# Many-head attention and sorted experts on one core: mean squares on ScalarE, projections a head earlier, roots ahead of the scatters, last gathers in pairs

## The chip, the cores and the metric

The kernel runs on one core of a Trainium2 chip. The metric is device microseconds (us) from the start to the end of one launch; less is better. The engines are PE (TensorE, matmuls), DVE (VectorE), ACT (ScalarE), POOL (GpSimd) and SP (SyncE, which here only issues DMAs). Each runs its own instruction stream in order and waits on semaphores.

## The reference, cut to what matters

32 sequences of 256 tokens with 128 features pass through four blocks, each followed by a layer norm:

```python
x = _layernorm(x + _L0_attn_ref(x, WQ, WK, WV))       # one head, causal: stage "sha"
x = _layernorm(x + _L0_ffn_ref(x, ...))               # stages "gqa" and "moe"
x = _layernorm(x + _L1_attn_ref(x, Wq, Wk, Wv, Wo))   # 16 heads of 8, pairs turned: stage "mha"
x = _layernorm(x + _L1_ffn_ref(x, ...))               # two layers of windowed attention + FFN

def _L0_ffn_ref(x, ...):
    h = rmsnorm(x, ln1_w)                 # x / sqrt(mean(x*x) + 1e-6) * weight
    q, k, v = (h @ W + b for W, b in ...) # 16 query heads and 4 key/value heads of 8
    q = rmsnorm(apply_rope(q), qn_w); k = rmsnorm(apply_rope(k), kn_w)
    out = softmax(causal(q @ k.T / sqrt(8))) @ v
    x = x + (out * sigmoid(out @ Wg + bg)) @ Wo + bo
    h2 = rmsnorm(x, ln2_w)
    top1 = argmax(h2 @ Wr + br)           # one of 8 experts for each token
    y = expert[top1](h2)                  # (u1 * sigmoid(u2)) @ W2 + b2, with u = h2 @ W1 + b1
    return x + y
```

## The kernel before, in words

The activations stay in SBUF, as 64 tiles of 128 tokens. The stages follow each other with a barrier between them.

**Many-head attention** (`many_head_attention`) is called twice: `gated=True` is the stage gqa (causal, 16 query and 4 key heads, root mean squares, a gate), `gated=False` the stage mha. It is a pipeline over the 32 sequences, written out by hand. In one `step(s)` PE makes the scores of sequence s head by head (h = 0 to 15, `both_scores`, L495 to L532): the scores `ps_s`, of which DVE takes each row's maximum (`maximum`, L905/L906 in gqa, L908 in mha), and, for a head that lies LAG heads back, the transposed scores `ps_st` with the maxima subtracted (`m_t`), which ACT turns into `probs` by Exp (L717). `weigh_values` (L548) multiplies four heads' `probs` with the values `v_ext`. PE's scores of head h wait for DVE's maximum of head h-2 and for ACT's Exp of the head before the last.

Between the heads stand the pieces of the neighbouring sequences. Those of the next one are in `begin(s + 1, slot)`, where slot is the head after which the piece runs: on PE `turn_x` (slot 0, L467) and `project_qkv` (slot 2, L473, into `front`), on ACT `take_x` (L650), on DVE `take_qkv` (slot 2, L834/L836 or L840/L841, `front` to `qk` and `v_ext`) and then the rotation. In mha the rotation's first multiply by the cosines (L877) ends slot 2; the bf16 pieces of the turned rows (`copy_highs` on ACT, L436; `round_keys`, `copy_mid` on DVE) follow in slots 8 to 10, and PE turns them in slots 11 to 13. `x_squares` (L820, gqa only) makes the mean squares of the next sequence on DVE at the start of a step, POOL makes the root `x_rms` from them (L739), and `take_qkv` multiplies by it. Those of the sequence two back are its outputs: `turn_outputs` (PE after head 4, L559), `normalise` (DVE, L917), `turn_attn`/`take_attn` (after head 5), `project_out` (after head 9). `take_m` (ACT, L663) copies `m_t`. The steps run as five written-out ones and a hardware loop of 9 iterations of 3 steps (L119), on every engine.

**The sorted experts** (`mixture_of_experts`, stage moe) sort the tokens by expert. The 64 tiles are 4 parts of 4 groups of 4 tiles (PARTS, PER, GROUP; group k of part q = k // 4). For each group DVE makes mean squares (`squares`, L1409), POOL the root `rms` (`x_norm`, L1342 and L1344), DVE the scaled rows (`scale_h`, L1420), PE the router's logits; DVE chooses (`choose`) and, when a part is complete, counts out a slot for each token (`assign`, L1445 to L1488). POOL then scatters the part's 16 tiles into sorted order in DRAM (`scatter(q)`, 16 indirect DMAs, L1354); SP loads them (`moe_xs`), PE turns them (L1216) and applies each tile's expert (L1228, L1237), with DVE's `gate_hidden` (L1494) between. Each part is 23 sorted tiles (n). After them POOL gathers the results back group by group (`gather`, 4 DMAs, L1365), DVE adds them (`add_back`, L1501), POOL makes the layer norm's root (`layer_norm`, L1372), DVE ends it (`normalise`). POOL's queue, in order, was:

```python
            for q in range(2):
                for k in range(q * PER, (q + 1) * PER):
                    x_norm(k)
                for k in range(q * PER, (q + 1) * PER):
                    start_sum(k)
                scatter(q)
```

and after that, for each part, roots and sums of the part two ahead, gathers of the part before, `layer_norm`, `scatter(q + 2)`.

Of the kernel before, what the change touches and what calls it, by code (L numbers as in the profile page):

```python
# [14 lines left out]
P = 128  # L15
# [337 lines left out]
def many_head_attention(nc, n_seq, x_res, out_res, consts, w, gated, ahead=()):  # L353
# [7 lines left out]
    scale = float(HD) ** -0.5  # L361
    with ExitStack() as stack:
# [33 lines left out]
        sq = room.sb("sq", [P, D])  # L396
# [26 lines left out]


# [37 lines left out]
        def _(pe):  # L462
# [117 lines left out]
            def begin(s, slot, after_attend, after_finish):  # L580
# [19 lines left out]
            def step(s, do_scores, attend, finish, do_front):  # L600
                for h in range(HEADS):
# [26 lines left out]
                    if finish:  # L628
                        if h == 4:
                            turn_outputs(s - 2, do_front)  # L630
                        if h == 5:
                            turn_attn(s - 2)
# [13 lines left out]
        def _(act):  # L646
# [26 lines left out]

            def begin(s, slot):
                if slot == 0:
                    take_x(s)
# [4 lines left out]
                if slot == 8:  # L681
                    copy_highs(s, q_rows, (0, 1, 2), "q_high_ready")
                if slot == 9:
# [22 lines left out]
            def step(s, do_scores, attend, finish, do_front):  # L706
                if do_front:
                    begin(s + 1, 0)
                for h in range(HEADS):
# [9 lines left out]
                    if attend and h == 0:  # L719
                        take_m(s - 1)  # L720
                    if finish:
                        if h == 2:
                            take_outputs(s - 2)
                        if h == 5:
# [88 lines left out]
        def _(dve):  # L813
            cos, sin = consts["cos"], consts["sin"]

            def x_squares(s):
                dve.wait_ge(x_loaded[s.slot], s.turn * 16 + 16)
                for t in range(TILES):
                    x = x_in[s.slot][:, t, :]
                    last = dve.tensor_tensor_reduce(sq[:, :], x, x, 1.0 / D, 0.0, ALU.mult, ALU.add, x_ms[:, t:t + 1])  # L820
                    dve.drain()
                last.then_inc(sem["x_ms_ready"], 1)

            def take_qkv(s):
# [47 lines left out]
            def begin(s, slot):  # L872
                if slot == 2:
                    take_qkv(s)
                    if not gated:
# [6 lines left out]
                if slot == 8:  # L882
                    round_keys(s)
                if slot == 9:
                    copy_mid(s, q_rows, rest_q, (5,), "q")
                if slot == 10:
# [111 lines left out]
            if gated:  # L998
                x_squares(Step(0, 0))
# [75 lines left out]
def mixture_of_experts(nc, n_groups, x_res, x1_res, consts, w, rows_in, rows_out, scattered, gathered):  # L1075
# [5 lines left out]
    PER = n_groups // PARTS  # L1081
    T = PER * GROUP
# [5 lines left out]
    with ExitStack() as stack:  # L1088
# [14 lines left out]
        sq = room.sb("sq", [P, D])  # L1103
        ms = [room.sb(f"ms{r}", [P, GROUP]) for r in range(2)]
        ms_eps = room.sb("ms_eps", [P, GROUP])
        rms = [room.sb(f"rms{r}", [P, GROUP]) for r in range(2)]
# [183 lines left out]
        def _(act):  # L1290
# [28 lines left out]

            for k in range(2 * PER):  # L1320
                take_h(k)
            last_n = PARTS * TILES_C - 1
# [15 lines left out]
        def _(pool):  # L1338
            def x_norm(k):
                pool.drain()  # L1340
                pool.wait_ge(sem["ms_ready"], k + 1)
                pool.tensor_tensor(ms_eps[:, :], ms[k % 2][:, :], eps_rms[:, 0:GROUP], ALU.add)  # L1342
                pool.drain()
                pool.tensor_tensor(rms[k % 2][:, :], ms_eps[:, :], neg_half[:, 0:GROUP], ALU.pow)\  # L1344
                    .then_inc(sem["rms_ready"], 1)
# [57 lines left out]
        def _(dve):  # L1403
            def squares(k):
                if k >= 2:
                    dve.wait_ge(sem["rms_ready"], k - 1)
# [1212 lines left out]
```

## Time and profile before

| | us |
|---|---|
| time before, median of 3 runs | 4067.61 (4066.99 to 4078.36) |
| the profiled execution's own time | 4068.39 |
| its span | 4066.4 |
| busy in the span: PE, DVE, ACT, POOL | 3269.7, 2891.4, 1931.8, 1705.4 |
| stage sha, gqa, moe, mha | 172, 832, 413, 773 |
| the two windowed layers | 1876 |

The span is the profiled stretch of the core; the profiled time is 2.0 us more. The stages' bounds (172, 1004, 1417 and 2190 us after the start) are read from the tile names in the time-ordered view. Idle time stands in brackets ahead of an instruction, with what ended it.

### The profile page before, as it was taken

Reading aid. Unit: us, or ns where it says so; the run is one execution under the profiler, and the core shown is the slowest. Engines: PE = TensorE matmul, PEld = TensorE weight load, DVE = VectorE, ACT = ScalarE, POOL = GpSimd, SP = SyncE. Lnnn points to the kernel's source line nnn. Section 1 sums busy time; section 2 is a strip of 40 time slices with the busy share of each in tenths; the row PEclk is TensorE's granted clock in tenths of the full one; section 3 lists DMA queues with packets and bytes.
Section 4 is the critical chain, followed back from the end, with each engine's and each line's share of the span. In section 5 each row is a group of like instructions: output and inputs, shape, how many; then the busy total and the mean of one; then the engine's idle time right before and its main releaser. Section 6 shows DMA issues by size and latency. Waiting matters only on the chain. (4 is left out here: it accounts for less than half of the span.)

```text
span 4066.4 us, 100338 instructions
## 1 busy us (share of the span) xinstructions
PE 3269.7 (80%) x35658; PEld 2056.8 (51%) x35677; DVE 2891.4 (71%) x7309; ACT 1931.8 (48%) x3774; POOL 1705.4 (42%) x1604
## 2 busy tenths in 40 slices
PE   6688888888367578888886888888887888888878
PEld 5445454454245344444443655555544555555644
DVE  6777677675434467777775888888645888888757
ACT  4445555554033246666664555555423455555422
POOL 1233333331435433333233656565423666565534
PEclk9889999999588889999998999999988999999989
DMA  2300000000012200000000010101011100101011
GB/s 80 102 29 6 6 6 6 6 4 1 29 49 69 70 13 7 5 6 5 6 2 21 22 26 21 26 21 25 14 42 28 27 22 21 26 21 26 18 36 48
DMA packets 171519, 101.57 MB, mean 25 GB/s; under 512 B 81306, under 2 KB 154572, under 8 KB 171340
## 3 DMA queue, kind: packets, MB, share of 16 engines
q1 hardware_dynamic: 167244, 91.02, 8.7%
q0 software_dynamic: 4096, 8.40, 0.7%
q8 instruction: 84, 1.38, 0.1%
q14 instruction: 95, 0.78, 0.1%
HBM read 34.23 MB, written 20.45 MB: 13 GB/s over the span
## 5 line engine op out<-in xcount | busy, mean ns | idle before, releaser
L2275 POOL TENSOR_TENSOR win_swapped<-win_raw,win_w_sin 128x512 f32<-128x512 f32 x256 | 380.1, 1506 | 467.5 <-ACT win_raw L2195 467.5
L1996 PE MATMUL win_bank<-win_w_w_qkv,win_h_t 128*128 128x512 f32 x768 | 393.5, 636 | 3.6 <-ACT win_h_t L2188 2.0
L908 DVE TENSOR_REDUCE mha_neg_top<-mha_ps_s 128x2 f32<-128x512 f32 x512 | 341.4, 685 | 62.9 <-PE mha_ps_s L517 59.3
L717 ACT ACTIVATE mha_probs<-mha_ps_st 128x512 f32<-128x512 f32 x512 | 293.3, 600 | 180.9 <-PE mha_ps_st L523 180.9
L717 ACT ACTIVATE gqa_probs<-gqa_ps_st 128x384 f32<-128x384 f32 x512 | 251.5, 491 | 258.6 <-PE gqa_ps_st L532 255.7
L2287 POOL TENSOR_TENSOR win_turned<-win_turned,win_swapped 128x1024 f32<-128x1024 f32 x128 | 352.6, 2755 | 21.4 <-issue 10.6
L2320 DVE TENSOR_TENSOR win_scaled<-win_turned,win_inv_norm 128x1024 f32<-128x1024 f32 x128 | 289.2, 2259 | 23.2 <-issue 22.9
L2195 ACT COPY win_raw<-win_bank 128x512 f32<-128x512 f32 x256 | 149.5, 585 | 189.9 <-PE win_bank L1996 177.7
L2266 DVE TENSOR_TENSOR win_turned<-win_raw,win_w_cos 128x1024 f32<-128x1024 f32 x64 | 200.0, 3126 | 37.0 <-ACT win_raw L2195 27.1
L905 DVE TENSOR_REDUCE gqa_neg_top<-gqa_ps_s 128x1 f32<-128x128 f32 x512 | 146.4, 286 | 103.6 <-PE gqa_ps_s L528 93.5
L906 DVE TENSOR_REDUCE gqa_neg_top<-gqa_ps_s 128x1 f32<-128x256 f32 x512 | 211.6, 413 | 0.1
L513 PE MATMUL mha_ps_s<-mha_k_t,mha_q_t 64*128 64x256 bf16 x512 | 147.8, 290 | 73.2 <-DVE mha_neg_top L908 45.4
L2214 ACT COPY win_qk_t<-win_bank 128x512 f32<-128x512 f32 x256 | 138.0, 589 | 126.0 <-PE win_bank L2002 126.0
L2328 DVE TENSOR_REDUCE win_neg_top<-win_ps_s 128x4 f32<-128x512 f32 x256 | 165.1, 687 | 45.8 <-PE win_ps_s L2019 37.4
L1996 PEld LDWEIGHTS win_bank<-win_w_w_qkv,win_h_t 128*128 128x128 f32 x768 | 123.1, 192 | 144.0 <-ACT win_raw L2195 80.7
L2266 POOL TENSOR_TENSOR win_turned<-win_raw,win_w_cos 128x1024 f32<-128x1024 f32 x64 | 151.8, 2372 | 98.3 <-DVE win_scaled L2320 98.3
L2002 PE MATMUL win_bank<-net_ident,win_scaled 128*128 128x128 f32 x1024 | 142.3, 283 | 60.0 <-DVE net_x_res L2354 42.0
L2056 PEld LDWEIGHTS win_ps_o<-win_v_ext,win_probs 128*64 128x64 f32 x4096 | 141.0, 138 | 96.6 <-issue 69.1
L2230 ACT ACTIVATE win_probs<-win_ps_t 128x512 f32<-128x512 f32 x256 | 138.9, 594 | 101.9 <-PE win_ps_t L2044 101.9
L2056 PE MATMUL win_ps_o<-win_v_ext,win_probs 128*64 128x65 f32 x4096 | 176.2, 229 | 13.1 <-DVE win_attn L2348 12.2
L511 PE MATMUL gqa_ps_s<-gqa_k_t,gqa_q_t 64*128 64x128 bf16 x512 | 117.6, 230 | 84.6 <-DVE gqa_neg_top L906 72.3
L2207 ACT COPY win_v_ext<-win_bank 128x512 f32<-128x512 f32 x128 | 74.7, 586 | 197.5 <-PE win_bank L1996 109.8
(352 smaller groups left out, 9632.7 us busy)
## 6 DMA issues: line engine op xcount, KB each, us to landing
win_v_ext<-win_v_ext SPq DMA_DIRECT2D x64, 260.0 KB, 3.4
win_v_ext<-win_v_ext SPq DMA_DIRECT2D x64, 130.0 KB, 3.3
moe_rows_in<-in_const_zeros SPq DMA_DIRECT2D x20, 256.0 KB
moe_xs<-moe_rows_in SPq DMA_DIRECT2D x20, 256.0 KB, 3.0
moe_rows_out<-moe_y SPq DMA_DIRECT2D x20, 256.0 KB
sha_x_in<-in_x SPq DMA_DIRECT2D x32, 128.0 KB, 2.2
net_x_res<-in_x SPq DMA_DIRECT2D x32, 128.0 KB, 2.2
gqa_x_in<-net_x_res SPq DMA_DIRECT2D x32, 128.0 KB, 2.0
```

The costliest lines, as they stand in the source:

```text
L513: pe.matmul(out[:, 0:S], q[:, 0:P], k[:, :], start=True, stop=True)
L717: act.activation(probs[:, (u ^ 1) % 8, 0:n_cols], ps_st[u % 2][:, 0:n_cols], ACT.Exp, scale=scale)\
L906: last = dve.tensor_reduce(neg_top[:, 1, h:h + 1], ps_s[h % 2][:, P:3 * P], AX_X, ALU.max, negate=True)
L908: last = dve.tensor_reduce(neg_top[:, :, h:h + 1], ps_s[h % 2][:, :].rearrange("p (t c) -> p t c", t=TILES), AX_X, ALU.max, negate=True)
L1996: pe.matmul(bank[t][:, :], h_t[:, t * P:(t + 1) * P], w_qkv[:, c, :], start=True, stop=True).then_inc(sem[done], 1)
L2056: last = pe.matmul(ps_o[group % 2][rows_of(p), at:at + VW], probs[h // 4][:, h % 4, blocks_of(b, 1)], v_ext[s.slot][:, b, h, :], start=Tru ...
L2195: act.copy(raw[c][:, t * LH:(t + 1) * LH, :], bank[t][:, :].rearrange("p (h d) -> p h d", d=LD)).then_inc(sem[f"{kind}_raw"], 1)
L2266: return eng.tensor_tensor(by_tile(turned[c]), by_tile(raw[c]), cos[c][:, :, :].unsqueeze(2).broadcast_to([P, TILES, LH, LD]), ALU.mult)
L2275: pool.tensor_tensor(b[:, :, :, a:a + LD // 2], x[:, :, :, other:other + LD // 2], sin[c][:, :, a:a + LD // 2].unsqueeze(2).broadcast_to(h ...
L2287: pool.tensor_tensor(turned[c][:, :, :], turned[c][:, :, :], swapped[c][:, :, :], ALU.add)\
L2320: dve.tensor_tensor(scaled[c][:, :, :], turned[c][:, :, :], inv_norm[:, c, :].unsqueeze(2).broadcast_to([P, TILES * LH, LD]), ALU.mult)\
L2328: dve.tensor_reduce(top[:, g, r, :, :], ps_s[r][:, :].rearrange("p (u t c) -> p u t c", u=2, t=TILES), AX_X, ALU.max, negate=True).then_in ...
```

## The change

It touches only the two functions above.

- gqa: the mean squares go from DVE to ACT, as two Square activations with an accumulated sum each, ahead of `take_x`.
- both attention stages: PE's `project_qkv` goes from slot 2 to slot 1, DVE's `take_qkv` keeps slot 2 and gets a wait on PE's `weigh_values` of the sequence whose `v_ext` it overwrites (from the fourth sequence on); ACT's `take_m` goes ahead of head 0's Exp.
- mha: the multiply by the cosines goes from the end of slot 2 to slot 3; the bf16 copies go two slots ahead on ACT and one on DVE; `turn_attn`/`take_attn` go from head 5 to head 6.
- moe: the mean squares go from DVE to ACT, a part at a time; POOL makes the roots of parts 0 and 1 before anything else and those of parts 2 and 3 right behind `scatter(0)` and `scatter(1)`; in the last part two gathers lie ahead of each layer norm.

```diff
@@ many_head_attention: PE begin, PE step, ACT
-                if slot == 2:
+                if slot == 1:
                     if after_attend:
                         pe.wait_ge(sem["mt_copied"], (s - 1).n)
                     project_qkv(s)
...
+            def x_squares(s):
+                act.wait_ge(x_loaded[s.slot], s.turn * 16 + 16)
+                if not (isinstance(s.n, int) and s.n == 0):
+                    act.wait_ge(sem["x_rms_ready"], s.n)
+                for t in range(TILES):
+                    last = act.activation(sq[:, t, :], x_in[s.slot][:, t, :], ACT.Square, scale=root_mean,
+                                          accum_out=x_ms[:, t:t + 1])
+                last.then_inc(sem["x_ms_ready"], 1)
...
                 if do_front:
                     begin(s + 1, 0)
+                if attend:
+                    take_m(s - 1)
...
-                    if attend and h == 0:
-                        take_m(s - 1)
@@ DVE take_qkv
                     dve.wait_ge(sem["qkv_done"], s.n * 2 + (t + 1))
+                    if t == 0 and not (isinstance(s.n, int) and s.n < 3):
+                        dve.wait_ge(sem["pv_done"], (s - 2).n * QUADS)
@@ DVE begin and step
                 if slot == 2:
                     take_qkv(s)
+                if slot == 3:
                     if not gated:
...
-                if do_front and gated:
-                    x_squares(s + 1)
@@ mixture_of_experts: ACT
+            def squares(q):
+                if q > 0:
+                    act.wait_ge(sem["ms_ready"], q * PER)
+                for k in range(q * PER, (q + 1) * PER):
+                    for t in range(GROUP):
+                        i = k % PER * GROUP + t
+                        last = act.activation(sq[:, i, :], group_tile(x1_res, k, t), ACT.Square,
+                                              scale=root_mean, accum_out=ms[:, q, i:i + 1])
+                    last.then_inc(sem["ms_ready"], 1)
+
+            squares(0)
             for k in range(2 * PER):
                 take_h(k)
+                if k % 2 == 1 and k // 2 + 1 < PARTS:
+                    squares(k // 2 + 1)
@@ POOL
+            x_norm(0)
+            x_norm(1)
             for q in range(2):
-                for k in range(q * PER, (q + 1) * PER):
-                    x_norm(k)
                 for k in range(q * PER, (q + 1) * PER):
                     start_sum(k)
                 scatter(q)
+                x_norm(q + 2)
             for q in range(PARTS):
                 for g in range(PER):
                     if q + 2 < PARTS:
-                        x_norm((q + 2) * PER + g)
                         start_sum((q + 2) * PER + g)
...
                 gather((PARTS - 1) * PER + g)
-                if g >= 1:
-                    layer_norm((PARTS - 1) * PER + g - 1)
+                if g >= 2:
+                    layer_norm((PARTS - 1) * PER + g - 2)
+            layer_norm(n_groups - 2)
             layer_norm(n_groups - 1)
```

In what follows the changed kernel's lines are some 3 to 20 higher. POOL's queue in moe, around the first scatter; ahead of the sums (L1348) stand four pairs of L1342 and L1344, of which the last is shown. Before:

```order
L1342 TENSOR_TENSOR moe_ms_eps<-moe_ms,net_rms_eps 128x4 [waits moe_ms_ready]
L1344 TENSOR_TENSOR moe_rms<-moe_ms_eps,net_neg_half 128x4
L1348 TENSOR_TENSOR net_x_res<-net_x_res 128x512 x4
L1354 DMA moe_rows_in<-moe_h,moe_slot 2944x128 [waits moe_slots_ready]
L1354 DMA moe_rows_in<-moe_h,moe_slot 2944x128 x15
L1342 TENSOR_TENSOR moe_ms_eps<-moe_ms,net_rms_eps 128x4 [waits moe_ms_ready]
L1344 TENSOR_TENSOR moe_rms<-moe_ms_eps,net_neg_half 128x4
L1342 TENSOR_TENSOR moe_ms_eps<-moe_ms,net_rms_eps 128x4 [waits moe_ms_ready]
```

and of the change (`x_norm` now L1362/L1364, the sums L1368, the scatter L1374), where eight such pairs stand ahead of the sums:

```order
L1362 TENSOR_TENSOR moe_ms_eps<-moe_ms,net_rms_eps 128x4 [waits moe_ms_ready]
L1364 TENSOR_TENSOR moe_rms<-moe_ms_eps,net_neg_half 128x4
L1368 TENSOR_TENSOR net_x_res<-net_x_res 128x512 x4
L1374 DMA moe_rows_in<-moe_h,moe_slot 2944x128 [waits moe_slots_ready]
L1374 DMA moe_rows_in<-moe_h,moe_slot 2944x128 x15
L1362 TENSOR_TENSOR moe_ms_eps<-moe_ms,net_rms_eps 128x4 [waits moe_ms_ready]
L1364 TENSOR_TENSOR moe_rms<-moe_ms_eps,net_neg_half 128x4
L1362 TENSOR_TENSOR moe_ms_eps<-moe_ms,net_rms_eps 128x4 [waits moe_ms_ready]
```

The four roots of part 1 now stand ahead of the scatter of part 0, and those of part 2 behind it.

PE's queue in the loop of gqa, from the mask that ends head 2's scores to head 3's first scores, before:

```order
L532 MATMUL gqa_ps_st<-net_mask_kq,net_ident_bf 128x2x128
L537 REGISTER_ALU
L548 MATMUL gqa_ps_pv<-gqa_probs,gqa_v_ext 32x256 [waits gqa_exp_done]
L548 MATMUL gqa_ps_pv<-gqa_probs,gqa_v_ext 32x256 x3
L548 MATMUL gqa_ps_pv<-gqa_probs,gqa_v_ext 32x128 x4
L471 REGISTER_ALU [waits gqa_mt_copied]
L473 MATMUL gqa_front<-net_gqa_qkv,gqa_x_t 128x224 [waits gqa_xt_copied]
L473 MATMUL gqa_front<-net_gqa_qkv,gqa_x_t 128x224
L608 REGISTER_ALU
L511 MATMUL gqa_ps_s<-gqa_k_t,gqa_q_t 128x128 [waits gqa_exp_done,gqa_max_done]
```

and of the change, from the mask that ends head 1's scores to head 2's first scores (`project_qkv` is L476, the scores L514 to L535):

```order
L531 MATMUL gqa_ps_s<-net_mask_qk,net_ident_bf 128x2x128
L535 MATMUL gqa_ps_st<-net_mask_kq,net_ident_bf 128x2x128
L474 REGISTER_ALU [waits gqa_mt_copied]
L476 MATMUL gqa_front<-net_gqa_qkv,gqa_x_t 128x224 [waits gqa_xt_copied]
L476 MATMUL gqa_front<-net_gqa_qkv,gqa_x_t 128x224
L611 REGISTER_ALU
L616 ISA [waits gqa_mt_copied,gqa_max_done]
L514 MATMUL gqa_ps_s<-gqa_k_t,gqa_q_t 128x128 [waits gqa_exp_done]
```

The two projections stood behind head 2's scores and `weigh_values`; now they stand right behind head 1's, and head 2's scores behind them.

DVE's queue in the loop of mha, from head 2's maximum on, before:

```order
L908 TENSOR_REDUCE mha_neg_top<-mha_ps_s 128x2 [waits mha_s_done]
L829 ISA
L840 COPY mha_qk<-mha_front 128x256 [waits mha_qkv_done]
L841 COPY mha_v_ext<-mha_front 128x16x8
L829 REGISTER_ALU
L840 COPY mha_qk<-mha_front 128x256 [waits mha_qkv_done]
L841 COPY mha_v_ext<-mha_front 128x16x8
L877 TENSOR_TENSOR mha_turned<-mha_qk,mha_rope_cos 128x512
L903 REGISTER_ALU
L908 TENSOR_REDUCE mha_neg_top<-mha_ps_s 128x2 [waits mha_s_done]
```

and of the change (`maximum` is L917, `take_qkv` L848/L849, the cosines L886):

```order
L917 TENSOR_REDUCE mha_neg_top<-mha_ps_s 128x2 [waits mha_s_done]
L835 ISA
L837 ISA [waits mha_qkv_done]
L848 COPY mha_qk<-mha_front 128x256 [waits mha_pv_done]
L849 COPY mha_v_ext<-mha_front 128x16x8
L835 REGISTER_ALU
L848 COPY mha_qk<-mha_front 128x256 [waits mha_qkv_done]
L849 COPY mha_v_ext<-mha_front 128x16x8
L912 REGISTER_ALU
L917 TENSOR_REDUCE mha_neg_top<-mha_ps_s 128x2 [waits mha_s_done]
L886 TENSOR_TENSOR mha_turned<-mha_qk,mha_rope_cos 128x512
```

The multiply by the cosines has moved behind head 3's maximum, and the first copy waits for `pv_done` too.

## Rows read from the trace of the kernel before

**Rows 1.** Busy time of each engine by stage (times x instructions)

```profile
core 0: us, PE busy (x) PEld busy (x) DVE busy (x) ACT busy (x) POOL busy (x), PEclk, DMA share, GB/s
172.00:1004.00 832.00, 704.96 (x7676) 401.98 (x7676) 575.83 (x2157) 438.30 (x960) 259.80 (x416) 0.94 0.06 17
1004.00:1417.00 413.00, 234.89 (x1198) 164.55 (x1217) 174.94 (x683) 102.67 (x250) 184.86 (x209) 0.76 0.18 50
1417.00:2190.00 773.00, 627.99 (x6848) 352.12 (x6848) 571.98 (x1304) 453.65 (x897) 227.24 (x320) 0.92 0.02 8
```

**Rows 2.** Waits, moe: waiting engine <- releaser: us, times, longest

```profile
DVE moe_h L1420 <- POOL moe_rms L1344: 62.9, 3, 21.3
```

**Rows 3.** In time, moe, POOL: part 0's scatter, and part 2's first DMA

```profile
1044.80 1.22 POOL L1354 DMA_INDIRECT moe_rows_in<-moe_h,moe_slot  x1 [12.69 <-DVEq L1488]
...
1063.99 0.96 POOL L1354 DMA_INDIRECT moe_rows_in<-moe_h,moe_slot  x1 [0.30 <-issue]
1067.01 0.20 POOL L1342 TENSOR_TENSOR moe_ms_eps<-moe_ms,net_rms_eps 128x4 f32<-128x4 f32 x1 [2.06 <-issue]
...
1180.40 1.03 POOL L1354 DMA_INDIRECT moe_rows_in<-moe_h,moe_slot  x1 [19.67 <-DVEq L1488]
```

**Rows 4.** DMA issues of the page: count, size, us to landing

```profile
moe_xs<-moe_rows_in SPq DMA_DIRECT2D x20, 256.0 KB, 3.0
```

**Rows 5.** In time, moe, DVE

```profile
1068.43 0.68 DVE L1420 TENSOR_SCALAR moe_h<-net_x_res,moe_rms 128x128 f32<-128x128 f32 x3 [20.52 <-POOL moe_rms L1344]
...
1095.17 0.42 DVE L1494 TENSOR_TENSOR moe_hidden<-moe_ps_u,moe_sig 128x256 f32<-128x256 f32 x1
...
1180.28 0.42 DVE L1494 TENSOR_TENSOR moe_hidden<-moe_ps_u,moe_sig 128x256 f32<-128x256 f32 x1 [0.19 <-issue]
...
1203.85 1.29 DVE L1420 TENSOR_SCALAR moe_h<-net_x_res,moe_rms 128x128 f32<-128x128 f32 x1 [21.11 <-POOL moe_rms L1344]
...
1221.42 0.68 DVE L1501 TENSOR_TENSOR moe_back<-moe_back,net_x_res 128x512 f32<-128x512 f32 x1
```

**Rows 6.** In time, moe, PE: first turn of the sorted rows

```profile
1089.01 1.06 PE L1216 MATMUL moe_ps_x<-net_ident,moe_xs 128*128 128x128 f32 x4
```

**Rows 7.** In time, moe, DVE: two of the mean squares

```profile
1014.22 0.29 DVE L1409 CUSTOM_DVE_ANT_0 moe_sq<-net_x_res 128x128 f32<-128x128 f32 x1 [0.24 <-issue]
1014.43 0.08 DVE L1409 DVE_READ_ACCUMULATOR2_ANT moe_ms<- 128x1 f32 x1
1014.64 0.29 DVE L1409 CUSTOM_DVE_ANT_0 moe_sq<-net_x_res 128x128 f32<-128x128 f32 x1
```

**Rows 8.** In time, sha, ACT: an activation with an accumulated sum

```profile
101.18 0.40 ACT L269 ACTIVATE sha_probs<-sha_scores,sha_bias 128x128 f32<-128x128 f32 x1 [1.35 <-DVE sha_bias L334]
101.49 0.19 ACT L269 ACTIVATION_READ_ACCUMULATOR sha_probs<-sha_scores,sha_bias 128x1 f32 x1
101.58 0.49 ACT L269 ACTIVATE sha_probs<-sha_scores,sha_bias 128x256 f32<-128x256 f32 x1
```

**Rows 9.** Waits, moe, from 1124 to 1176 us

```profile
PE moe_ps_a L1237 <- DVE moe_hidden L1494: 4.2, 3, 1.6
```

**Rows 10.** In time, moe, POOL: a layer norm between two gathers

```profile
1395.41 0.30 POOL L1372 TENSOR_TENSOR moe_var_eps<-moe_mean_var,net_ln_eps 128x4 f32<-128x4 f32 x1 [1.95 <-issue]
...
1397.09 1.08 POOL L1365 DMA_INDIRECT moe_back<-moe_rows_out,moe_slot  x1 [0.19 <-issue]
```

**Rows 11.** In time, gqa, PE and DVE: a loop's start

```profile
486.94 0.23 PE L511 MATMUL gqa_ps_s<-gqa_k_t,gqa_q_t 64*128 64x128 bf16 x1
...
492.41 0.22 PE L511 MATMUL gqa_ps_s<-gqa_k_t,gqa_q_t 64*128 64x128 bf16 x1 [3.55 <-DVE gqa_neg_top L906]
...
490.72 0.29 DVE L820 CUSTOM_DVE_ANT_0 gqa_sq<-gqa_x_in 128x128 f32<-128x128 f32 x1 [3.32 <-issue]
...
491.64 0.29 DVE L905 TENSOR_REDUCE gqa_neg_top<-gqa_ps_s 128x1 f32<-128x128 f32 x1 [0.21 <-issue]
...
495.68 0.42 DVE L834 SCALAR_TENSOR_TENSOR gqa_qk<-gqa_front,gqa_x_rms,net_gqa_b_qkv 128x192 f32<-128x192 f32 x1 [1.89 <-PE gqa_front L473]
```

**Rows 12.** DMA queues, 484 to 492 us: packets, MB, share

```profile
q14 instruction: 2, 0.02, 0.7%
```

**Rows 13.** In time, gqa, DVE: a step inside the loop

```profile
618.03 0.42 DVE L834 SCALAR_TENSOR_TENSOR gqa_qk<-gqa_front,gqa_x_rms,net_gqa_b_qkv 128x192 f32<-128x192 f32 x1 [0.85 <-PE gqa_front L473]
...
620.81 0.37 DVE L917 RECIPROCAL gqa_inv<-gqa_front 128x16 f32<-128x16 f32 x2 [0.36 <-PE gqa_front L559]
```

**Rows 14.** In time, gqa, ACT: before `take_x`

```profile
488.02 0.47 ACT L650 ACTIVATE gqa_x_t<-gqa_front,net_gqa_ln 128x256 f32<-128x256 f32 x1 [1.28 <-PE gqa_front L467]
```

**Rows 15.** Waits, mha, from 1450 to 2150 us, PE

```profile
PE mha_ps_s L513 <- DVE mha_neg_top L908: 42.5, 60, 1.9
...
PE mha_ps_s L513 <- ACT mha_probs L717: 21.3, 31, 0.8
```

More of the change, by code:

```diff
@@ L361, in many_head_attention @@
     scale = float(HD) ** -0.5
+    root_mean = float(D) ** -0.5
     with ExitStack() as stack:
@@ L421, in vhead @@
             return h * NV // HEADS
+        turned_at = 8 if gated else 6
         def piece(rows, place):
@@ L630, in step @@
                             turn_outputs(s - 2, do_front)
-                        if h == 5:
+                        if h == (5 if gated else 6):
                             turn_attn(s - 2)
@@ L680, in begin @@
                     act.square(squares[:, :, :], qk[:, :, :]).then_inc(sem["squared"], 1)
-                if slot == 8:
+                if slot == turned_at:
                     copy_highs(s, q_rows, (0, 1, 2), "q_high_ready")
-                if slot == 9:
+                if slot == turned_at + 1:
                     copy_highs(s, k_rows, (3, 4), "k_high_ready")
@@ L723, in step @@
                             take_outputs(s - 2)
-                        if h == 5:
+                        if h == (5 if gated else 6):
                             take_attn(s - 2)
@@ L814, in _ @@
             cos, sin = consts["cos"], consts["sin"]
[L816 to L822, printed above, removed]
             def take_qkv(s):
@@ L881, in begin @@
                         norm_heads(s, part)
-                if slot == 8:
+                if slot == (8 if gated else 7):
                     round_keys(s)
-                if slot == 9:
+                if slot == turned_at + (1 if gated else 2):
                     copy_mid(s, q_rows, rest_q, (5,), "q")
-                if slot == 10:
+                if slot == turned_at + (2 if gated else 3):
                     copy_mid(s, k_rows, rest_k, (1, 5), "k")
@@ L1081, in mixture_of_experts @@
     PER = n_groups // PARTS
+    root_mean = float(D) ** -0.5
     T = PER * GROUP
@@ L1102, in mixture_of_experts @@
         h_t = room.sb("h_t", [D, COLS])
[L1103 to L1106, printed above, removed]
+        sq = room.sb("sq", [P, T, D])
+        ms = room.sb("ms", [P, PARTS, T])
+        ms_eps = room.sb("ms_eps", [P, PARTS, T])
+        rms = room.sb("rms", [P, PARTS, T])
         logits = room.sb("logits", [P, GROUP, EXPERTS])
@@ L1338, in _, with x_norm @@
         def _(pool):
[L1339 to L1345, printed above, removed]
+            def x_norm(q):
+                for k in range(q * PER, (q + 1) * PER):
+                    tiles = slice(k % PER * GROUP, k % PER * GROUP + GROUP)
+                    pool.wait_ge(sem["ms_ready"], k + 1)
+                    pool.tensor_tensor(ms_eps[:, q, tiles], ms[:, q, tiles], eps_rms[:, 0:GROUP], ALU.add)
+                    pool.drain()
+                    pool.tensor_tensor(rms[:, q, tiles], ms_eps[:, q, tiles], neg_half[:, 0:GROUP], ALU.pow)\
+                        .then_inc(sem["rms_ready"], 1)
             def start_sum(k):
@@ L1403, in _ @@
         def _(dve):
-            def squares(k):
-                if k >= 2:
-                    dve.wait_ge(sem["rms_ready"], k - 1)
-                for t in range(GROUP):
-                    x = group_tile(x1_res, k, t)
-                    last = dve.tensor_tensor_reduce(sq[:, :], x, x, 1.0 / D, 0.0, ALU.mult, ALU.add,
-                                                    ms[k % 2][:, t:t + 1])
-                    dve.drain()
-                last.then_inc(sem["ms_ready"], 1)
             def scale_h(k):
@@ L1420, in scale_h @@
                     last = dve.tensor_scalar(h[q % 2][:, k % PER * GROUP + t, :], group_tile(x1_res, k, t),
-                                             rms[k % 2][:, t:t + 1], None, ALU.mult)
+                                             rms[:, q, k % PER * GROUP + t:k % PER * GROUP + t + 1], None, ALU.mult)
                 last.then_inc(sem["h_ready"], 1)
@@ L1541, in _ @@
                 for k in range(q * PER, (q + 1) * PER):
-                    squares(k)
-                    if k % PER:
-                        scale_h(k - 1)
+                    scale_h(k)
                     if k % PER >= 2:
@@ L1547, in _ @@
                 last = (q + 1) * PER - 1
-                scale_h(last)
                 choose(last - 1)
@@ L1556, in _ @@
                     front = (q + 2) * PER + i // 5
-                    if i in (0, 5, 10, 15):
-                        squares(front)
                     if i in (1, 6, 11, 16):
```

6 lines of the change are left out of this document (3 added, 3 removed).

## The prediction

> **What bounds the kernel now.** I read the busy time by stage first [rows 1]. In gqa and mha PE is busy for 85% and 81% of the stage (704.96 of 832 us, 627.99 of 773): there a step can lose only what PE stands still. In moe no engine reaches 60% (PE 234.89 of 413), so there the stage is a chain of waits. The waits of that stretch then name three large ones: DVE's `scale_h` waits for POOL's `rms` three times, 62.9 us in all [rows 2]. In time order the reason is visible: POOL issues a scatter from 1044.80 to 1063.99 + 0.96 = 1064.95, sixteen DMAs in 20.2 us, 1.28 each; the roots of the next part stand behind it in the queue, 1067.01 being the first [rows 3], and DVE resumes at 1068.43 after 20.52 us of nothing [rows 5]. The same at 1203.85 (21.11); the third is the rest, 62.9 - 20.52 - 21.11 = 21.3. All of moe's path goes through DVE's queue, because `gate_hidden`, on which PE's second matmuls wait, stands in it behind `scale_h`.
>
> In the attention stages I looked at PE's idle time. Where the loop of gqa jumps back, DVE stands for 3.32 us and "issue" ended it, nothing that the trace shows; PE, done with head 1, waits 3.55 us for DVE's maximum; and DVE then waits 1.89 us for the projections, which PE has only now begun [rows 11]. In mha PE waits 42.5 us for DVE's maximum and 21.3 for ACT's Exp (31 times, 0.68 each) [rows 15].
>
> **The change, part by part: moe.** Four terms.
>
> (a) The front. The first `gate_hidden` starts at 1095.17 [rows 5], because DVE routes part 1 ahead of it and that stood behind the scatter. Now part 1 is routed while POOL scatters part 0: DVE's work between 1068.43 and 1095.17 is 26.7 us, and the other way to `gate_hidden` is scatter 20.2 + loading the sorted rows 3.0 [rows 4] + PE's first turn to `gate_hidden`, 1095.17 - 1089.01 = 6.2 [rows 5, 6] = 29.4. The second is longer. When does the scatter start? DVE loses 16 pairs of squares at 0.42 each (the interval of [rows 7]), 6.7 us; ACT gets them at 0.40 each (an activation of 128x128 with its accumulated sum starts 0.40 before the next, 101.18 to 101.58 [rows 8]), and part 1's sixteen, 6.4 us, stand between ACT's copies of groups 1 and 2. I take a start 1.3 us earlier, 1043.5 (range 1040 to 1045). `gate_hidden` at 1043.5 + 29.4 = 1072.9: **-22.3**.
>
> (b) Part 0's tiles lose the stall of 21.3, the three waits of PE for `hidden` that come with it, 4.2 [rows 9], and an estimated 1.5 of matmuls at half clock behind the standstill (the stage's granted clock is 0.76 [rows 1]): **-27**.
>
> (c) Part 1. From its first `gate_hidden`, 1180.28, to the first `add_back`, 1221.42, are 41.1 us, 21.1 of them the stall [rows 5]. But the scatter of part 2 starts at 1180.40, with this stretch [rows 3], and `add_back` needs a gather that stands behind it: 20.2 + five POOL instructions at 1.28 (a sum, four gathers) 6.4 + 1.5 to land = 28.1. So a new wait of 28.1 - 20.0 = 8 us takes the place of the old one: **-13**, and 3 for PE's waits as in (b).
>
> (d) The tail. A layer norm between two gathers costs POOL 1.95 + 1.65 = 3.6 (to the next gather's start, 1397.09) [rows 10]; but the last `add_back` stands on DVE behind a `normalise` that needs that same layer norm. I take **-0.3**, between 0 and -3.6.
>
> Sum of moe: 22.3 + 27 + 13 + 3 + 0.3 = **-65.6**; from -57 (scatter at 1045, no clock, none of the 3) to -76.
>
> **gqa.** At the jump back, PE's two projections fill its own wait of 3.55, and DVE's first maximum comes 0.8 earlier (491.64 - 490.72 less a short issue), since the squares are off DVE. Head 2's scores start at about 491.6 instead of 492.41; from there to `take_qkv` it was 495.68 - 492.41 = 3.3, of which 1.89 was the wait for the projections. So `take_qkv` at 493.0, **-2.6** for each of 9 iterations: -23.4. In an ordinary step `take_qkv` waits 0.85 for the projections and `normalise` 0.36 for `turn_outputs` [rows 13]. The projections are there now, but the copy also waits for `weigh_values` behind head 2's scores, which frees `v_ext`; PE's own work of this stretch stays the same. Bounds: 0 (the wait only changes its name) and 1.2. I take 0.45, nearer the lower end, as PE is 85% busy: 32 x 0.45 = -14.4. ACT's two squares (0.8) lie in ACT's wait of 1.28 ahead of `take_x` [rows 14]; without that cover they would cost up to 0.8 a step. Sum **-37.8**, from -10 to -45.
>
> Whether the stall of 3.32 itself stays is open. Two instruction packets are all the DMA traffic in that window [rows 12], so DVE was being refilled with code; the loop of mha shows no such stall, and its DVE body has 177 rows in the queue's order against 264 here (252 after the change). The Trainium skill, Runtime: NRT & Kernel Launch, section "Instruction fetch mechanics", says that a taken branch whose target is outside the two pages held stalls for a fetch. The trace agrees for a long body; by that rule 252 rows is still long, the stall stays, and the sum is as it is; where it went, 9 x 1.7 = 15 us more would be won, since PE's projections already cover half.
>
> **mha.** `take_m` and the copies move off the place where Exp of heads 10 and 11 was late: 21.3 us [rows 15] go, if nothing takes their place. The cosines (slot 3) now delay head 4's maximum instead of head 3's, and `turn_attn` moves a head back; by hand both give as much as they take. **-21**, from 0 to -45 (all of it, and half of the 42.5 for DVE).
>
> **Sum.** -65.6 - 37.8 - 21.3 = -124.7 against the profiled execution's own 4068.4, which stands 0.8 over the median of the runs: 3944. Each term is an independent stage behind a barrier, so they add.
>
> **The rivals.**
> 1. *The attention stages give little.* PE, busy at 81 to 85%, meets the same wait under another name in each step (`pv_done` for `qkv_done`, the maximum for Exp). For it: DVE's waits of 0.85 and 0.36 are small and next to each other; against it: the 3.55 at the jump back is plainly PE's to fill. Then gqa 15, mha 0, moe 60 to 66: 3988 to 3993. Chance 0.22.
> 2. *The attention stages give more.* The stall at the jump back goes too (-15), or the clock: mha's is 0.92 [rows 1], and 773 us at 0.92 instead of 0.96 (half of what is missing) would be 628 x 0.04 = 25 us of matmuls. 3944 - 15 = 3929 down to 3905. Chance 0.2.
> 3. *moe gives half.* POOL's queue is the bound: with the roots of part 2 behind `scatter(0)` waiting for ACT's squares, the sums and `scatter(1)` start late, and part 1's rows too. It would need a delay above 25 us, since part 0's tiles alone take 58 (85.1 from 1095.17 to 1180.28, less 27). moe then gives 33 less: 3977. Chance 0.06.
> 4. *Slower.* ACT takes 0.8 of squares and `take_m`'s copy, an estimated 0.4, ahead of head 0's Exp in each step of gqa, 0.4 in mha. PE's next heads wait for that Exp, and DVE, held in `take_qkv` until PE's `weigh_values` has had it too, then gives its maxima late: the price is paid twice, 2 x 32 x (1.2 + 0.4) = 102 us. With moe's gain alone that is 4068 - 66 + 102 = 4104. It decides from 66 / 64 = 1.0 us a step in both stages, where nothing else is won there. Against it: ACT has 1.28 idle just in front [rows 14] and is busy for 53% of gqa [rows 1]. Chance 0.02.
>
> **How the numbers follow.** 0.5 for the sum as it stands (3925 to 3970), 0.22, 0.2, 0.06 and 0.02 for the rivals. From 3905 to 3998 all but the ends of rivals 1, 2 and 4 are held. Faster by over 0.3% (12 us, about what a measurement of this kernel can tell from no change) 0.97, within 0.01, slower 0.02.
>
> **What would show it.** In moe: no wait of `scale_h` for `rms` of 20 us; first `gate_hidden` at 1072.9 less what gqa gave; a wait of about 8 us before the first `add_back`; the stage at 347 us. In gqa: no PE wait of 3.55 at the jump back, `take_qkv` 2.6 earlier against the iteration's start, an iteration of three steps shorter by 4; the 3.32 of "issue" still there, now ahead of the first maximum. In mha: PE's 21.3 us for Exp gone and its wait for the maximum no longer than 42.5. The prediction is wrong if DVE's waits in a step of gqa sum up to what they did, or if moe's path moves to POOL's scatters.

## The result, and the profile after

The changed kernel takes 3898.45 us (median of 4 runs, 3895.88 to 3899.69) against 4067.3 for the kernel before: a ratio of 0.9578, 95% interval 0.9561 to 0.9596, or 169 us less. The forecast was 3944 with a range from 3905 to 3998: the sign was right, the time lies below the range.

Where the 169 us came from is read first from the stages. The busy time by stage of the changed kernel (columns as in [rows 1]); the stages now end at 964.5, 1307.3 and 2020.7 us:

```profile
172.00:964.50 792.50, 689.58 (x7676) 394.66 (x7676) 565.91 (x2029) 454.78 (x1088) 259.98 (x416) 0.96 0.06 17
964.50:1307.30 342.80, 235.75 (x1217) 165.76 (x1217) 146.47 (x555) 120.87 (x378) 184.13 (x209) 0.79 0.21 61
1307.30:2020.70 713.40, 609.53 (x6848) 346.35 (x6848) 553.12 (x1304) 453.77 (x897) 229.43 (x320) 0.95 0.03 9
```

| stage | before | after | measured | forecast |
|---|---|---|---|---|
| gqa | 829.9 | 790.4 | -39.5 | -37.8 |
| moe | 413.8 | 343.6 | -70.2 | -65.6 |
| mha | 773.9 | 714.3 | -59.6 | -21.3 |
| windowed layers | 1875.1 | 1875.5 | +0.4 | 0 |

Here each stage is measured from one of its own instructions to the same one of the next (the first table multiply on DVE, the last tanh on ACT, the first copy of the cosines, the first copy of `win_h_t`), so that the two kernels are cut at the same places. The experiments below give their stages by the same cuts. The forecast missed by 45.5 us; 38 of them are mha's, 5 moe's and 2 gqa's. That gqa's sum came out nearly as forecast was luck, as the experiments show.

**moe** in time order, changed kernel: DVE's first `gate_hidden`, then its first `add_back`.

```profile
1030.07 0.42 DVE L1505 TENSOR_TENSOR moe_hidden<-moe_ps_u,moe_sig 128x256 f32<-128x256 f32 x1 [4.42 <-ACT moe_sig L1311]
...
1115.16 0.69 DVE L1512 TENSOR_TENSOR moe_back<-moe_back,net_x_res 128x512 f32<-128x512 f32 x1 [11.68 <-DMA moe_back<-moe_rows_out,moe_slot]
```

and POOL's first scatter:

```profile
1000.88 1.22 POOL L1374 DMA_INDIRECT moe_rows_in<-moe_h,moe_slot  x1 [8.30 <-DVEq L1499]
```

Add 39.5 to compare with the times of before. The scatter starts at 1040.4 (forecast 1043.5), `gate_hidden` at 1069.6, 29.2 behind it (forecast 29.4), and `add_back` at 1154.7, 66.7 earlier than in [rows 5], with a wait of 11.7 ahead of it for the gather (forecast 8). No wait of DVE for the roots is left.

**gqa.** Waits of DVE in the changed kernel, 172 to 964 us, the largest of those that "issue" ended (nothing that the profile shows):

```profile
DVE gqa_guess L63 <- issue: 0.4, 1, 0.4
DVE gqa_head_rms L68 <- issue: 0.4, 1, 0.4
DVE gqa_neg_top L914 <- issue: 0.2, 1, 0.2
```

The 3.32 us at the jump back [rows 11] are gone. The prediction counted nine of them, one for each iteration; the trace of before has eight, of 3.1 to 3.3 us, one for each jump back. The packets that bring DVE its code are gone too: from 600 to 900 us, inside the loop, the DMA queues of the kernel before, and then of the changed one, have

```profile
q14 instruction: 20, 0.16, 0.2%
```

```profile
q14 instruction: 1, 0.01, 0.0%
```

DVE's waits for PE, the kernel before (172 to 1004 us) and then the changed one (172 to 964 us):

```profile
DVE gqa_neg_top L905 <- PE gqa_ps_s L528: 93.5, 151, 1.9
DVE gqa_qk L834 <- PE gqa_front L473: 36.4, 40, 2.1
```

```profile
DVE gqa_neg_top L914 <- PE gqa_ps_s L531: 136.0, 195, 2.2
DVE gqa_qk L842 <- PE gqa_ps_pv L551: 9.0, 29, 0.4
DVE gqa_qk L842 <- PE gqa_front L476: 2.5, 1, 2.5
```

The waits in `take_qkv` fell from 36.4 to 11.5 us, and those of the maxima for the scores rose by 42.5.

**mha.** PE's waits in the changed kernel, 1340 to 1981 us, to set beside [rows 15]:

```profile
PE mha_ps_s L516 <- DVE mha_neg_top L917: 22.3, 74, 0.8
...
PE mha_front L562 <- DVE mha_v_ext L849: 17.7, 29, 0.7
...
PE mha_front L568 <- DVE mha_attn L930: 4.8, 21, 0.3
...
PE mha_ps_s L516 <- ACT mha_probs L733: 1.3, 3, 0.6
```

and the kernel before had a fourth wait, which the prediction did not weigh:

```profile
PE mha_front L565 <- DVE mha_attn L921: 23.7, 30, 0.8
```

The stage's 59.6 us can be written down from these: maxima 42.5 - 22.3 = 20.2, Exp 21.3 - 1.3 = 20.0, attention rows 23.7 - 4.8 = 18.9, against them a new wait of 17.7, and PE's busy time 628.0 - 609.5 = 18.5 for the same instructions. The sum is 59.9. It tells where PE lost less time, not yet which edit did it; the experiments do. The last item goes with the clock: its granted level in the stage rose from 0.92 to 0.95. By the trace's clock records PE was at the lower level (1.2 GHz) 24 times and 119 us in mha before, 2 times and 66 us after; in gqa 11 times and 96 us before, 2 times and 57 us after. In the loops themselves it now never falls.

One instruction became faster. The multiply by the cosines on DVE, of before and of the changed kernel (count: shortest/median/longest in ns, first and last start):

```profile
L877 DVE TENSOR_TENSOR mha_turned<-mha_qk,mha_rope_cos x32: 1257/1267/1269, 1428.9 to 2121.1; 128x512 f32<-128x512 f32 x32
```

```profile
L886 DVE TENSOR_TENSOR mha_turned<-mha_qk,mha_rope_cos x32: 691/693/1262, 1319.2 to 1953.6; 128x512 f32<-128x512 f32 x32
```

### The profile page after: what moved, and what is told of

It reads as the page before. It is cut to its first block and busy times, and to the rows that moved or that the text cites. A ratio compares the mean times of both kernels' runs of the same rounds, so it can differ in the third digit from the quotient of the medians.

```text
span 3897.5 us, 100282 instructions
## 1 busy us (share of the span) xinstructions
PE 3238.9 (83%) x35677; PEld 2045.0 (52%) x35677; DVE 2833.2 (73%) x7053; ACT 1966.8 (50%) x4030; POOL 1704.7 (44%) x1604
## 5 line engine op out<-in xcount | busy, mean ns | idle before, releaser
L917 DVE TENSOR_REDUCE mha_neg_top<-mha_ps_s 128x2 f32<-128x512 f32 x512 | 340.9, 687 | 82.9 <-PE mha_ps_s L520 81.8
L516 PE MATMUL mha_ps_s<-mha_k_t,mha_q_t 64*128 64x256 bf16 x512 | 143.1, 281 | 32.6 <-DVE mha_neg_top L917 25.7
L514 PE MATMUL gqa_ps_s<-gqa_k_t,gqa_q_t 64*128 64x128 bf16 x512 | 116.9, 228 | 59.6 <-DVE gqa_neg_top L915 51.2
```

What stands on the lines that cost most here:

```text
L917: last = dve.tensor_reduce(neg_top[:, :, h:h + 1], ps_s[h % 2][:, :].rearrange("p (t c) -> p t c", t=TILES), AX_X, ALU.max, negate=True)
```

## Experiments

Each is given with its stages where they tell something; the changed kernel's are gqa 790, moe 344, mha 714. Numbers of one stage come from one profiled execution; a stage that a kernel below leaves untouched differs by up to 5 us from the same stage elsewhere, and that is how exactly a stage can be read. A "clock drop" is a stretch of PE at the lower clock level. Times are medians, ratios those to the kernel before.

**The attention stages alone** (moe as before).

> The attention stages of the change with the sorted experts of before. My reading of the two traces: the stages add, so moe is back at 413 us and the time is 3898 + 70 = 3968, gqa stays at 792 and mha at 713. Rival: part of what moe gained comes from how gqa ends (clock, late gathers), then moe is not 413 but 5 us or more off it, and the time below 3960 or over 3976.

3969.0 us, 0.9757 (0.9741 to 0.9773). moe 414.4, gqa 792.4, mha 713.1: the stages add, and moe's 70 us are its own.

**A longer loop body in gqa**: 18 memsets of one element, six a step.

```diff
             def step(s, do_scores, attend, finish, do_front):
+                if gated:
+                    for i in range(6):
+                        dve.memset(pad[0:1, i:i + 1], 0.0)
```

> The changed kernel with six added memsets of one element at the start of each step on DVE in gqa, 18 in the loop's body, about what the change took out of it. Theory A (code length): the stall of 3.3 us ended by issue at each jump back returns, nine times, on DVE before head 0's maximum, with code packets beside it and the clock falling behind it; gqa is 15 to 30 us longer than 792. Theory B (the stall belonged to the mean squares as the first instruction, or to their wait): no such stall, gqa within 6 us of 792 (the memsets themselves are 0.06 us each, in DVE's idle time).

3927.0 us, 0.9661 (0.964 to 0.9681); gqa 818.8, the others unmoved. In time order, DVE at the jump back, and the code packets from 600 to 900 us:

```profile
489.44 0.20 DVE L967 MEMSET gqa_pad<- 1x1 f32 x6 [3.27 <-issue]
489.71 0.29 DVE L915 TENSOR_REDUCE gqa_neg_top<-gqa_ps_s 128x1 f32<-128x128 f32 x1
```

```profile
q14 instruction: 21, 0.17, 0.2%
```

The stall, the packets and eight more clock drops (10 against 2) are back, 28 us in all, with no mean square on DVE. So the cause is the code that the body holds, not the mean squares that stood first in it. DVE's waits, 172 to 985 us:

```profile
DVE gqa_pad L967 <- issue: 25.8, 10, 3.3
...
DVE gqa_guess L68 <- issue: 4.0, 9, 0.5
```

Eight stalls of 3.1 to 3.3 us and nine short ones further on in the body are 29.2 us of DVE. For PE the stage's 28.4 us are two nearly equal halves: 14.9 more of standing, and 13.5 more of busy time (703.1 against 689.6) for the same instructions, with 28 us more at the lower clock level.

**A third of that**: two memsets a step, 6 in the body.

> The changed kernel with two added memsets at the start of each step on DVE in gqa, 6 in the loop's body, a third of what brought the stall back. Theory A: the body's length has a bound, and 6 more stay below it or pass it: either no stall and gqa within 3 us of 791, or the whole of it, 3.3 us nine times and 818. Rival: the stall grows with the length, then a third of it, gqa near 800.

3896.2 us (2 runs), gqa 791.9, the code packets as few as in the changed kernel. DVE's waits, 172 to 964 us:

```profile
DVE gqa_pad L967 <- issue: 4.8, 10, 0.6
```

So it is a bound and not a slope: with 6 added DVE stands 0.53 us at each jump back, without packets, and the stage is within the reading; with 18 all of it is there. The trace has, drains and register instructions included, 303 records of DVE in one iteration of the changed kernel and 310 with pad2, which do not stall, 322 before the change and 323 with pad6, which do. That the length decides, and not where the loop comes to lie in DVE's code, is not shown: the memsets stand in the written-out steps too and move the loop.

**Only gqa's mean squares moved, on the kernel before.**

```diff
@@ DVE step
-                if do_front and gated:
-                    x_squares(s + 1)
@@ ACT begin
                 if slot == 0:
+                    if gated:
+                        x_squares(s)
                     take_x(s)
```

> The kernel before with only the mean squares of gqa moved from DVE to ACT. Theory A (code length): DVE's stall at the jump back goes and gqa is 25 to 40 us shorter than 830, nearly all that the whole change gave it. Rival: without the projections' and take_m's new places it gives under 20.

4025.5 us, 0.9898 (0.9882 to 0.9915); gqa 787.1, which is 42.8 less than before: within the reading, all that the whole change reaches there (39.5). DVE has no stall, gqa 3 clock drops. The 42.8 are more than the 28 of pad6, since this edit takes the squares themselves off DVE too, whose busy time in the stage falls by 17.9.

**The projections back in slot 2**, in mha and then in gqa.

```diff
-                if slot == 1:
+                if slot == (1 if gated else 2):    # and the other way round for gqa
```

> The changed kernel with the projections of mha back in slot 2 on PE (gqa keeps slot 1). Theory A: DVE's take_qkv waits for them again, some 1.4 us a step instead of 0.55, the cosines meet POOL's multiplies later and PE waits for the maximum more: mha 8 to 20 us longer than 714. Rival: DVE waits for the weighing of v_ext at the same place anyway, so the projections' place is worth under 4 us.

> The changed kernel with the projections of gqa back in slot 2 on PE. Theory A (the body's length gave most): no stall at the jump back, gqa 5 to 15 us longer than 791. Theory B (as the prediction had it, the projections fill PE's wait): 20 us or more.

mha: 3896.9 us, 0.9577 (0.9561 to 0.9593), mha 709.8. gqa: 3898.4 us, 0.9582 (0.9566 to 0.9598), gqa 790.4. Theory A missed in both, and in gqa theory B too; in mha the rival held. The move is worth nothing in gqa and perhaps costs 4 us in mha, no more than a stage can be read to. With the projections in slot 2, mha has this (waits, 1340 to 1981 us, PE, then DVE):

```profile
PE mha_ps_s L516 <- DVE mha_neg_top L917: 39.5, 102, 0.8
```

```profile
DVE mha_qk L848 <- PE mha_front L476: 45.1, 31, 1.6
```

DVE waits 45.1 us for the projections, PE more often for the maxima, but the new wait of 17.7 (`turn_outputs` for `front`, L562) is gone. PE stands about as long, in other places.

**`take_m` back behind head 0's Exp**, alone, and with both projections in slot 2.

> The changed kernel with ACT's copy of the maxima behind head 0's Exp again, in both attention stages. Theory A: it is worth nothing where the copies' places are new, gqa and mha within 4 us of 791 and 714. Rival: PE waits for it behind head 2, 0.3 to 0.4 us a step, and each stage is 5 to 12 us longer.

> The changed kernel with the projections back in slot 2 in both attention stages and ACT's copy of the maxima back behind head 0's Exp. Theory A: the copy was only late for the projections in slot 1, so without them it costs nothing, gqa within 4 us of 790 and mha within 5 of 710, about 3893 in all. Rival: the copy's place is worth its 11 and 14 us by itself (Exp of head 0 or head 2's scores wait for it), then 3915 or more.

Alone: 3923.1 us, 0.9641 (0.9625 to 0.9657), gqa 801.4, mha 728.2. With the projections back too: 3894.6 us, 0.9571 (0.9555 to 0.9587), gqa 790.2, mha 709.7. So the copy's place pays only for what the projections' place costs: in slot 1 PE reaches them before ACT has copied. The waits of PE in mha with the copy back and the projections in slot 1:

```profile
PE mha_front L476 <- ACT mha_m_t L666: 14.0, 29, 0.5
```

Those two edits together are worth nothing.

**The cosines back in slot 2**, on the changed kernel, and **moved alone, on the kernel before.**

```diff
                 if slot == 2:
                     take_qkv(s)
+                if slot == 3:        # this line alone, on the kernel before
                     if not gated:
                         dve.drain()
                         dve.tensor_tensor(turned, qk, rope_cos, ALU.mult)
```

> The changed kernel with the multiply by the cosines in mha back at the end of slot 2. Theory A (DVE and POOL meet at one port): it starts within 0.1 us of POOL's first multiply again and takes 1.26 us instead of 0.69; PE waits for the maximum more, clock drops may return, mha 10 to 25 us longer than 713. Theory B (its place doesn't matter, the copies' places do): mha at most 5 us longer. Either way gqa and moe stay.

> The kernel before with only the multiply by the cosines of mha moved behind head 3's maximum. Theory A: it takes 0.69 instead of 1.26 us and mha is 15 to 30 us shorter than 774, with fewer than the 24 clock drops. Rival: alone it gives under 8, since PE still waits for Exp and the attention rows.

Back: 3927.0 us, 0.9648 (0.9632 to 0.9664), mha 742.7, the multiply at 1.27 us, 16 clock drops. Alone: 4021.0 us, 0.9886 (0.9869 to 0.9902), mha 725.8, the multiply at 0.69 us, 5 clock drops and 47 us at the lower level instead of 119. One line gives 48 of the stage's 60 us. The expectation was too low: two thirds of the 48 are PE's busy time, which fell from 628.7 to 595.5 by the stage's cuts. Undone on the changed kernel the same line costs 28, so what the parts of mha's change give alone does not add up to what they give together.

**Only the meeting of DVE's and POOL's multiplies taken away, on the kernel before.** The cosines stay in slot 2; POOL waits for them before its multiplies by the sines.

```diff
@@ POOL rotate
+                if not gated:
+                    pool.wait_ge(sem["cos_ready"], s.n + 1)
                 pool.tensor_tensor(b[:, :, 0:4], x[:, :, 4:8], rope_sin[:, :, 0:4], ALU.mult)
                 pool.tensor_tensor(b[:, :, 4:8], x[:, :, 0:4], rope_sin[:, :, 4:8], ALU.mult)
                 pool.drain()
-                if not gated:
-                    pool.wait_ge(sem["cos_ready"], s.n + 1)
```

> The kernel before, the cosines at their old place on DVE; only POOL's wait for them stands ahead of its two multiplies by the sines instead of behind, so that POOL starts after the cosines. Theory A (the meeting): the cosines take 0.69 instead of 1.26 us, head 3's maximum comes 0.57 earlier, mha is 12 to 45 us shorter than 774 and clock drops are fewer, though POOL ends later. Theory B (the place): at most 8 us shorter.

4021.0 us, 0.9882 (0.9865 to 0.9898), mha 727.1 with 4 clock drops: the same gain from the old place. The cosines here, and POOL's two multiplies of one step in time order:

```profile
L877 DVE TENSOR_TENSOR mha_turned<-mha_qk,mha_rope_cos x32: 691/692/694, 1427.3 to 2075.3; 128x512 f32<-128x512 f32 x32
```

```profile
1737.37 0.72 POOL L750 TENSOR_TENSOR mha_swapped<-mha_qk,mha_rope_sin 128x256 f32<-128x256 f32 x1 [9.54 <-DVE mha_turned L877]
1738.05 0.72 POOL L751 TENSOR_TENSOR mha_swapped<-mha_qk,mha_rope_sin 128x256 f32<-128x256 f32 x1
```

In the kernel before, the same step of the pair looked so (POOL; DVE's multiply started at 1758.42 and took 1.26):

```profile
1758.40 0.73 POOL L748 TENSOR_TENSOR mha_swapped<-mha_qk,mha_rope_sin 128x256 f32<-128x256 f32 x1 [8.68 <-DVE mha_v_ext L841]
1759.09 1.17 POOL L749 TENSOR_TENSOR mha_swapped<-mha_qk,mha_rope_sin 128x256 f32<-128x256 f32 x1
```

```profile
1758.42 1.26 DVE L877 TENSOR_TENSOR mha_turned<-mha_qk,mha_rope_cos 128x512 f32<-128x512 f32 x1
```

The one that comes second loses most of the time for which the other still runs: POOL began 0.02 earlier, with 0.71 to go, and DVE took 0.57 longer; POOL's second multiply began with 0.59 of DVE's to go and took 1.17 instead of 0.72. In the changed kernel they still meet, the other way round: DVE's multiply takes 0.69 and POOL's second one 1.20 (median), and no cost of that shows: bef_port, where POOL's takes 0.72, gives what bef_cos gives.

**The bf16 copies back**, on the changed kernel, and **moved alone, on the kernel before.**

```diff
-        turned_at = 8 if gated else 6
+        turned_at = 8                 # and round_keys, copy_mid back to 8, 9, 10
```

> The changed kernel with the bf16 copies of mha back in their old slots (ACT 8 and 9, DVE 8, 9 and 10). Theory A: PE's 21 us of waits for Exp behind heads 10 and 11 return, and with them perhaps clock drops: mha 15 to 30 us longer than 713. Theory B: Exp was late through take_m's place, not the copies; then mha is at most 5 us longer.

> The kernel before with only the bf16 copies of mha moved ahead. Theory A: the 21 us of PE's waits for Exp go and mha is 12 to 25 us shorter than 774. Rival: the wait goes to DVE's maxima, under 8 us.

Back: 3917.2 us, 0.9631 (0.9615 to 0.9647), mha 732.4, 18 more, PE's waits for Exp at 22.2 us again. Alone: 4049.3 us, 0.9954 (0.9938 to 0.9971), mha 753.2, 20.7 less. This is the term that the prediction had, at its price.

**The turn of the attention rows back behind head 5.**

> The changed kernel with the turn of the attention rows in mha back behind head 5. Theory A: PE waits 0.8 us for DVE there in each step as before (23.7 us in all): mha 12 to 25 us longer than 714. Rival: the maxima that DVE is late with take the same time at another head, under 5 us.

3919.0 us, 0.9631 (0.9615 to 0.9647), mha 727.5, 13 more; this profiled execution was the fastest of the four (3910.3), and by the medians the kernel is 20.6 slower than the changed one. PE waits 32.6 us for DVE's attention rows again.

**moe: the roots behind the scatters**, the mean squares still on ACT; and **the tail as before.**

```diff
             x_norm(0)
-            x_norm(1)
...
                 scatter(q)
-                x_norm(q + 2)
+                if q == 0:
+                    x_norm(1)
...
                     if q + 2 < PARTS:
+                        if g == 0:
+                            x_norm(q + 2)
```

> The changed kernel with POOL's roots of parts 1 to 3 back behind scatters 0 to 2; the mean squares stay on ACT. Theory A: the three stalls of DVE for the roots, some 20 us each, are back and moe is 45 to 65 us longer than 343. Rival: with the mean squares made early they are only part of what moe gained, under 40 us.

> The changed kernel with a layer norm behind each of the last gathers but the first, as before. Prediction's term: 0.3 us, at most 3.6. Rival: the gathers in pairs lose nothing at the end and move the last landing by 3 us, then moe is 3 us longer. Either way within what the whole time can tell; the stage's length decides.

Roots: 3944.0 us, 0.9692 (0.9676 to 0.9708), moe 390.2, 46.6 more; DVE's waits, 960 to 1360 us:

```profile
DVE moe_h L1433 <- POOL moe_rms L1364: 69.4, 5, 23.6
```

The roots' place is thus two thirds of moe's 70; that the other third comes with the mean squares off DVE follows by subtraction, and no run here separates it further. Tail: 3899.3 us, 0.9586 (0.957 to 0.9602), moe 344.0: nothing, as forecast.

**What was found to give nothing left out, and a step more in moe**: the projections in slot 2, ACT's mean squares of parts 1 to 3 each one pair of groups later.

> The changed kernel with the projections back in slot 2 in both attention stages, and in moe the mean squares of parts 1, 2 and 3 each a pair of groups later on ACT, so that none stand between the copies of part 0. Reading of the traces: mha 4 shorter, and part 0's third group's logits come up to 4 us earlier, with them the first scatter and all of moe: 3898 - 8 = 3890. Rival: the roots of part 1 then come late for DVE and moe stays at 343.

3896.4 us, 0.958 (0.9564 to 0.9596), gqa 790.1, moe 344.4, mha 710.3. The squares' place is worth nothing; by the medians no kernel here is clearly faster than the changed one, as the intervals overlap (3894.6 was the lowest median).

## Why the prediction was right and wrong

- **moe, right in mechanism and size.** The scatter, `gate_hidden` and `add_back` each started within 3.3 us of the forecast, and the stage came within 4.6. One price was off: a mean square on ACT takes 0.29 and not the 0.40 of another activation [rows 8]:

```profile
982.78 0.29 ACT L1332 ACTIVATE moe_sq<-net_x_res 128x128 f32<-128x128 f32 x1
982.98 0.19 ACT L1332 ACTIVATION_READ_ACCUMULATOR moe_sq<-net_x_res 128x1 f32 x1
983.07 0.29 ACT L1332 ACTIVATE moe_sq<-net_x_res 128x128 f32<-128x128 f32 x1
```

  Sixteen of them take 4.7 instead of 6.4, which is part of the earlier scatter.
- **gqa, right by sum and wrong by cause.** The step "the stall stays, and PE's two projections fill its own wait: -2.6 for each iteration", with 0.45 for each step, gave 37.8. pad6 is that case, the change with the stall in it: it gives 11 (829.9 to 818.8, its memsets included). The projections' move gives nothing (790.4 without it), and the mean squares off DVE give 42.8 alone. The prediction's own sign of being wrong, that DVE's waits sum up to what they did, came true: what `take_qkv` no longer waits for, the maxima wait for. The stall was weighed in rival 2, at 15 us if it went. For PE's standing that was right (14.9); the 13.5 of busy time behind it were not in it. "By that rule 252 rows is still long" had no number behind it, and the stall went.
- **mha, wrong by 38 us, and here the forecast failed.** The term of 21.3 for Exp was right (20.0 in the waits, 20.7 alone on the kernel before). The step that failed is "by hand both give as much as they take", said of the cosines and of `turn_attn`. The cosines' move gives 48 alone and costs 28 when undone; the turn of the attention rows costs 13 when undone. The working moved an instruction of 1.26 us from ahead of one maximum to ahead of the next, and took its length for given. That 1.26 was too long was in the trace before: the sum of two 128x512 f32 tiles on DVE takes 0.68 there (`moe_back`, [rows 5]), and POOL started its own multiply 0.01 to 0.02 us ahead of this one in all 32 steps.
- **The clock, weighed in rival 2 and left out of the sum.** Rival 2 had 25 us for it in mha; PE's busy time fell by 18.5 there and by 704.96 - 689.58 = 15.4 in gqa, for which it had nothing. It is not an edit's work apart from the waits: pad6 and cos_slot2 brought back 8 and 14 drops in their own stages, and bef_squares, bef_cos and bef_port took away 8, 19 and 20. But not each wait costs the clock: copies_back, attn_h5 and take_m_back made mha 13 to 18 us longer with 4 or 5 drops and hardly more PE busy time (611.0 with copies_back against 610.2, by the stage's cuts). What makes the difference stays open. Before the drop at 1739.2 in mha of before, PE had waited 0.81 us for a maximum and 0.82 for the attention rows (it went on at 1737.11 and 1738.54); two steps on it waited 0.88 and 0.75 at the same places (1783.58 and 1784.94), and no drop followed.
- **The range.** Its lower end of 3905 is the sum less both parts of rival 2 (3944 - 15 - 25 = 3904), and holds nothing for a term of the sum that is too small. With moe's 5 more it would have been 3899. That this is close to the measured time is luck again: gqa gave 2 us more than its term, not 15, and mha 38 more, not 25.

## What to carry to other kernels

When an instruction takes near twice the time of its like on the same engine, look what POOL runs at that instant before moving anything: in this kernel one semaphore wait moved by three lines gave 47 us. Where a stall ended by nothing stands at a loop's jump back, with code packets beside it, try a body a dozen instructions shorter: here it was worth 28 us. And where PE's clock falls behind a wait, price the wait with the clock, by PE's busy time in a kernel without it: here it made half of the stall's cost and two thirds of the cosines', and hardly any of what the copies cost when they were put back.

## What the runs showed of the hardware that was not expected

- A DVE multiply with both inputs in SBUF (128x512) and a POOL multiply in SBUF (128x256) hold each other up: DVE 0.69 us alone, 1.27 when POOL began first; POOL 0.72 alone, 1.17 to 1.20 when DVE began first.
- DVE was refilled with code at the jump back of its loop with 18 instructions more in the body than the changed kernel has, and not with 6 more: 21 packets in 300 us against 1, and 3.1 to 3.3 us of standstill at each of the eight jumps.
- In mha's 774 us the lower clock level took 119 us in 24 pieces, most of them 3.4 us long, two in three steps; with 0.57 us less of DVE's time in each step 5 pieces were left (bef_cos).
